# Attention scores from six part products, with two heads in 64-row tiles of TensorE

## The diff under test

Six of the nine part products are kept, which makes 48 rows a head, so that two heads fit into the 128 partitions, one in each half ("lane"): 48 rows of products, padding, and three rows for the negated maximum from row 61 of the lane. Query rows are written to DRAM in the order of parts 0 0 0 1 1 2 or the like, key rows to match; a part that occurs several times is broadcast by the store, and each part is stored when it is made. The scores of a unit run with heads 2p and 2p+1 in different lanes. Fills alternate between the lanes, with 61 rows each; the mask is added by two products of 64 rows. The ones rows are no longer loaded: all key rows are preset to one, query rows to zero.

```diff
-ROWS = 9 * DK
-TAIL = P - 3
-LOADED = 6 * 16
+ROWS = 6 * DK
+LANE = P // 2
+FILLED = LANE - 3
+HP = HG // 2
+PAIR_OF_ONES = 1.0 + 0x3F80 / 2.0 ** 23
+LOADED = 4 * 16
...
-                sp.wait_ge(pool_zero, 5)
-                sp.wait_ge(const_done, 2 + 2 * NG)
-                for g in range(NG):
-                    sp.dma_start(G.ka[TAIL:P, g, :, :], ones_row[:, :, :]).then_inc(G.ones_in, 16)
                 store_parts(sp, G, 0)
-                sp.wait_ge(G.ones_in, 16 * NG)
-                sp.wait_ge(G.parts_out[0][0], 16)
+                sp.wait_ge(G.padded, 2 * NG)
+                sp.wait_ge(G.parts_out[0][0], 48)
...
-                    for tile in (G.ka, G.qa):
-                        pool.memset(tile[64:P, g, :, :].rearrange("p h t -> p (h t)").bitcast(F32), 0.0).then_inc(const_done, 1)
+                    for tile, value in ((G.ka, PAIR_OF_ONES), (G.qa, 0.0)):
+                        pool.memset(tile[:, g, 0:HP, :].rearrange("p h t -> p (h t)").bitcast(F32), value).then_inc(G.padded, 1)
...
-                pool.memset(ones_row[:, :, :], 1.0).then_inc(pool_zero, 1)
...
+                dve.memset(G.eyes[:, :], 0.0).then_inc(mask_done, 1)
+                dve.wait_ge(mask_done, 1)
+                for lane in range(2):
+                    lanes, own = slice(LANE * lane, LANE * (lane + 1)), slice(LANE * lane, LANE * (lane + 1))
+                    dve.tensor_copy(G.eyes[lanes, LANE:P], G.ident[lanes, own]).then_inc(mask_done, 1)
+                dve.tensor_copy(G.mask_qk[LANE:P, 0:LANE], G.mask_qk[LANE:P, LANE:P]).then_inc(mask_done, 1)
+                dve.wait_ge(mask_done, 4)
+                dve.memset(G.mask_qk[LANE:P, LANE:P], NEG).then_inc(mask_done, 1)
...
 def store_parts(sp, G, c):
-    sp.wait_ge(G.lo_done, 2 * c + 1)
-    sp.dma_start(G.rows_d[0].rearrange("(a d) h t -> (d h) a t", a=3)[:, :, tokens], G.part[:, 0, :, c, :])\
-        .then_inc(G.parts_out[0][c], 16)
+    def store(i, part, blocks):
+        n = len(range(6)[blocks])
+        sp.dma_start(rows[i][:, blocks, tokens], G.part[:, i, part, c, :].unsqueeze(1).to_broadcast([P, n, CH]))\
+            .then_inc(G.parts_out[i][c], 16)
+
+    sp.wait_ge(G.hi_done, 2 * c + 1)
+    store(0, 0, slice(1, 4))
+    sp.wait_ge(G.hi_done, 2 * c + 2)
+    store(1, 0, slice(0, 5, 2))
+    sp.wait_ge(G.rest_done, 4 * c + 3)
+    store(0, 1, slice(0, 6, 5))
+    sp.wait_ge(G.rest_done, 4 * c + 4)
+    store(1, 1, slice(1, 6, 4))
...
+def load_rows(engine, G, i, g, tokens, landed):
+    for lane in range(2):
+        heads = slice(HG * g + lane, HG * (g + 1), 2)
+        engine.dma_start((G.qa, G.ka)[i][LANE * lane:LANE * lane + ROWS, g, 0:HP, tokens], G.rows_d[i][:, heads, tokens])\
+            .then_inc(landed, 16)
...
             for a in parts:
-                engine.dma_start(qa[TAIL + a:TAIL + a + 1, g, :, :].rearrange("o h (t c) -> o (h t) c", c=P),
-                                 neg_t[32 * a:32 * a + 32, :]).then_inc(neg_in, 16)
+                for lane in range(2):
+                    row, at = LANE * lane + FILLED + a, 32 * a + 16 * lane
+                    engine.dma_start(qa[row:row + 1, g, 0:HP, :].rearrange("o h (t c) -> o (h t) c", c=P),
+                                     neg_t[at:at + 16, :]).then_inc(neg_in, 16)
...
                         for h in range(heads):
-                            mm = pe.matmul(bank[:, nk * h:nk * (h + 1)], qa[0:TAIL, g, h0 + h, chunk(i, P)],
-                                           ka[0:TAIL, g, h0 + h, k0:k0 + nk], start=True, stop=True, skip_group_check=True)
+                            mm = pe.matmul(bank[:, nk * h:nk * (h + 1)], qa[rows, g, at + h, chunk(i, P)],
+                                           ka[rows, g, at + h, k0:k0 + nk], start=True, stop=True, skip_group_check=True)
                             if diagonal:
-                                mm = pe.matmul(bank[:, nk * (h + 1) - P:nk * (h + 1)], G.identb[:, :], G.mask_qk[:, :],
-                                               start=False, stop=True, skip_group_check=True)
+                                first = nk * (h + 1) - P
+                                pe.matmul(bank[:, first:first + P], G.eyes[lanes, LANE:LANE + P],
+                                          G.mask_qk[lanes, 0:P], start=False, stop=True, skip_group_check=True)
+                                mm = pe.matmul(bank[:, first + LANE:first + P], G.eyes[lanes, 0:P],
+                                               G.mask_qk[lanes, 0:LANE], start=False, stop=True, skip_group_check=True)
                         mm.then_inc(piece_psum, 1)
...
                     for k in range(2):
-                        mm = pe.matmul(score_bank[u % 2][:, k, 0:n], ka[:, g, 2 * p + k, chunk(j, P)],
-                                       qa[:, g, 2 * p + k, q0:q0 + n], start=True, stop=True)
+                        rows = slice(LANE * k, LANE * (k + 1))
+                        mm = pe.matmul(score_bank[u % 2][:, k, 0:n], ka[rows, g, p, chunk(j, P)],
+                                       qa[rows, g, p, q0:q0 + n], start=True, stop=True)
```

More of the change, by code:

```diff
@@ L145, in stage_front @@
         mag = m.sb("mag", [P, 2, 2])
-        ones_row = m.sb("ones_row", [3, HG, S], BF16)
         h = m.sb("h_attn", [P, T])
         rest = m.sb("rest", [P, 2, 2, CH])
-        part, lo_done = G.part, G.lo_done
+        part, lo_done, hi_done, rest_done = G.part, G.lo_done, G.hi_done, G.rest_done
         x_in = [mem.sem(f"x_in{c}") for c in range(NC)]
@@ L153, in stage_front @@
         pool_zero, const_done = mem.sem("pool_zero"), mem.sem("const_done")
-        centre_done = mem.sem("centre_done")
+        centre_done, mask_done = mem.sem("centre_done"), mem.sem("mask_done")
         silu_done = mem.sem("silu_done")
@@ L211, in _ @@
                 for g in range(NG):
[L212 to L214 removed]
+                    for tile, value in ((G.ka, PAIR_OF_ONES), (G.qa, 0.0)):
+                        pool.memset(tile[:, g, 0:HP, :].rearrange("p h t -> p (h t)").bitcast(F32), value).then_inc(G.padded, 1)
                 for k in range(2):
                     pool.memset(G.va_g[k][:, :, :, :], 0.0).then_inc(pool_zero, 1)
[L217 to L218 removed]
+                pool.wait_ge(pool_zero, 4)
                 for k in range(2):
@@ L253, in _ @@
                 act.activation(G.decay[:, :], G.bank[7][:, 4 * DECAY:4 * DECAY + 4], ACT.Exp).then_inc(wo_kept, 1)
-                act.wait_ge(G.parts_out[1][0], 32)
+                act.wait_ge(G.parts_out[1][0], 48)
+                act.wait_ge(G.padded, 2 * NG)
                 load_keys(act, G, 0, chunk(0), G.qk_in)
@@ L386, in store_parts @@
 def store_parts(sp, G, c):
-    tokens = chunk(c)
+    tokens, rows = chunk(c), [G.rows_d[i].rearrange("(a d) h t -> (d h) a t", a=6) for i in range(2)]
+    def store(i, part, blocks):
[10 more added lines that the diff above has]
+    store(1, 1, slice(1, 6, 4))
     sp.wait_ge(G.lo_done, 2 * c + 1)
-    sp.dma_start(G.rows_d[0].rearrange("(a d) h t -> (d h) a t", a=3)[:, :, tokens], G.part[:, 0, :, c, :])\
-        .then_inc(G.parts_out[0][c], 16)
+    store(0, 2, slice(4, 5))
     sp.wait_ge(G.lo_done, 2 * c + 2)
-    for at, n in ((0, 3), (3, 2)):
-        sp.dma_start(G.rows_d[1][DK * at:DK * (at + n)].rearrange("(a d) h t -> (d h) a t", a=n)[:, :, tokens],
-                     G.part[:, 1, 0:n, c, :]).then_inc(G.parts_out[1][c], 16)
+    store(1, 2, slice(3, 4))
+def load_rows(engine, G, i, g, tokens, landed):
[3 more added lines that the diff above has]
+            .then_inc(landed, 16)
 def load_queries(engine, G, g, tokens, landed):
-    for r in range(3):
-        engine.dma_start(G.qa[3 * DK * r:3 * DK * (r + 1), g, :, tokens], G.rows_d[0][:, HG * g:HG * g + HG, tokens])\
-            .then_inc(landed, 16)
+    load_rows(engine, G, 0, g, tokens, landed)
 def load_keys(engine, G, g, tokens, landed):
-    for r in range(3):
-        engine.dma_start(G.ka[3 * DK * r:3 * DK * (r + 1), g, :, tokens],
-                         G.rows_d[1][DK * r:DK * (r + 3), HG * g:HG * g + HG, tokens]).then_inc(landed, 16)
+    load_rows(engine, G, 1, g, tokens, landed)
 def stage_core(nc, G, A):
@@ L416, in stage_core @@
     SCALE = 1.0 / math.sqrt(DK)
-    FILLS = [(h, n, i, k0, min(CH, (i + 1) * P - k0), i if k0 == 0 else 4 + i)
+    FILLS = [(lane, at, n, i, k0, min(CH, (i + 1) * P - k0), i if k0 == 0 else 4 + i)
              for i in range(8) for k0 in range(0, (i + 1) * P, CH)
-             for n in [min(HG, CH // min(CH, (i + 1) * P - k0))] for h in range(0, HG, n)]
+             for n in [min(HP, CH // min(CH, (i + 1) * P - k0))] for at in range(0, HP, n) for lane in range(2)]
     NF = len(FILLS)
-    HALF = sum(i < 4 for _, _, i, _, _, _ in FILLS)
+    HALF = sum(f[3] < 4 for f in FILLS)
     BLOCKS = [(g, c) for g in range(NG - 2) for c in range(NC)] + [(g, c) for c in range(NC) for g in range(NG - 2, NG)]
@@ L443, in stage_core @@
     NTURN = len(TURNS)
```

(61 more changed lines are left out.)

1 line of the change is left out of this document (removed).

## The computation

```python
h = _layernorm(x) * (1 + ca) + sa
Q, K, V = split_heads(h @ WQ.T), split_heads(h @ WK.T), split_heads(h @ WV.T)   # 16 heads of 8
scores = jnp.einsum('bhqd,bhkd->bhqk', Q, K) / jnp.sqrt(8.0)
scores = jnp.where(causal, scores, NEG)
m = jnp.max(scores, axis=-1, keepdims=True)
e = jnp.exp(scores - m)
out = jnp.einsum('bhqk,bhkd->bhqd', e / jnp.sum(e, axis=-1, keepdims=True), V)
x = x + ga * (merge_heads(out) @ WO.T)
...   # then a mixture of experts, an RWKV layer and a second mixture
```

## The kernel as it stood

| | before |
|---|---|
| median time of 2 runs | 560.56 us (559.73 to 561.39) |
| profiled execution: its time, its span on core 0 | 560.95 us, 559.2 us |
| TensorE busy | 498.3 us (89%) in 2638 products |
| VectorE busy | 410.5 us (73%) |
| ScalarE busy | 334.3 us (60%) |
| GpSimd busy | 200.1 us (36%) |

### Profiler output for the unedited kernel

How to read it: one execution, slowest core, us unless ns; L and a number is a source line. 1 busy time by engine, 2 the same in 40 slices (tenths; PEclk the granted TensorE clock), 3 DMA queues, 4 the chain that set the end, 5 groups by cost and what they waited for, 6 DMA issues and landing times. The chain is left out here.

```text
span 559.2 us, 8086 instructions; the slowest of 8 cores (550.9 to 559.2 us)
## 1 busy us (share of the span) xinstructions
PE 498.3 (89%) x2638; PEld 336.0 (60%) x2638; DVE 410.5 (73%) x789; ACT 334.3 (60%) x630; POOL 200.1 (36%) x223
## 2 busy tenths in 40 slices
PE   7758999998999798889899999689999999998987
PEld 5554443433322466667578887477686686776975
DVE  3748989987917159879798898587787787787525
ACT  3210345665787787445556655576877977976454
POOL 9600202433525285504448997720410410000000
PEclk9888999999998989999999999999999999999999
DMA  4082055002022475089965400300001004000000
GB/s 119 8 234 72 16 108 133 12 12 67 15 64 66 92 144 124 10 136 152 325 204 159 131 1 1 121 22 0 6 1 57 0 6 94 0 1 2 1 1 9
DMA packets 27925, 38.15 MB, mean 68 GB/s; under 512 B 6466, under 2 KB 17840, under 8 KB 27440
## 3 DMA queue, kind: packets, MB, share of 16 engines
q1 hardware_dynamic: 26404, 35.99, 25.5%
q10 hardware_dynamic: 1480, 1.66, 1.2%
HBM read 33.85 MB, written 2.49 MB: 65 GB/s over the span
## 5 line engine op out<-in xcount | busy, mean ns | idle before, releaser
L938 ACT ACTIVATE pt<-psum 128x1024 f32<-128x1024 f32 (+3 forms) x96 | 75.8, 812 | 73.2 <-PE psum L797 72.1
L1050 DVE TENSOR_REDUCE part_max<-psum 128x1 f32<-128x512 f32 (+3 forms) x152 | 90.0, 655 | 18.2 <-PE psum L780 14.1
L997 ACT ACTIVATE va_g<-psum 128x512 f32<-128x512 f32 x66 | 39.4, 598 | 50.2 <-PE psum L874 45.3
L724 POOL TENSOR_SCALAR_AFFINE_SELECT pt<-pt 128x256 f32<-128x256 f32 x64 | 25.8, 407 | 104.5 <-ACT pt L938 104.2
L777 PE MATMUL psum<-ka,qa 125*128 125x512 bf16 (+3 forms) x192 | 56.6, 341 | 5.8 <-DMA ka<-rows_k 3.0
L872 PE MATMUL psum<-h_hi,moe_hi 128*128 128x512 f32 x132 | 53.7, 407 | 3.7 <-ACT va_g L997 3.7
L128 PE MATMUL psum<-ident,centre 128*128 128x128 f32 x370 | 48.2, 287 | 6.3 <-DVE identb L302 4.1
L873 PE MATMUL psum<-h_hi,moe_lo 128*128 128x512 f32 x132 | 52.5, 398 | 0.0
L874 PE MATMUL psum<-h_lo,moe_hi 128*128 128x512 f32 x132 | 52.1, 395 | 0.0
L128 PEld LDWEIGHTS psum<-ident,centre 128*128 128x128 f32 x370 | 46.9, 203 | 8.6 <-POOL ka L213 4.0
L797 PE MATMUL psum<-qa,ka 128*128 128x512 bf16 (+3 forms) x192 | 47.4, 334 | 4.5 <-DMA qa<-neg_t 2.3
(11 more groups left out here) (310 smaller groups left out, 1136.6 us busy)
## 6 DMA issues: line engine op xcount, KB each, us to landing
qa<-comb_rows SPq DMA_DIRECT2D x32, 256.0 KB, 7.3
ka<-comb_rows SPq DMA_DIRECT2D x32, 256.0 KB, 8.2
moe_raw<-in_moe_w SPq DMA_DIRECT2D x33, 192.0 KB, 3.3
wt_c<-in_channel_w SPq DMA_DIRECT2D x4, 512.0 KB, 3.6
qa<-rows_q SPq DMA_DIRECT2D x9, 192.0 KB
ka<-rows_k SPq DMA_DIRECT2D x9, 192.0 KB
part_od<-acc SPq DMA_DIRECT2D x16, 64.0 KB, 2.1
wmod<-in_L_wmod ACTq DMA_DIRECT2D x2, 384.0 KB, 7.0
```

Of the source, the lines that this page charges most:

```text
L938: act.activation(pt[:, u % 4, :, 0:n], score_bank[u % 2][:, :, 0:n], ACT.Exp, scale=SCALE)\
L997: act.activation(sg[n % 2], gate_bank[n % 2][:, :], ACT.Silu).then_inc(silu_done, 1)
L1050: dve.tensor_reduce(part_max[:, h0:h0 + heads, slot], bank_of("fill", f)[:, 0:heads * nk].rearrange("p (h n) -> p h n", h=heads), AX_X, AL ...
```

## A guess before measuring

A chain was taken to bound the kernel up to 40 us, then the running maxima on VectorE to about 154 us, with TensorE nearly as full. The terms 3 + 2 + 5 - 1 = 9 us gave about 551.5 us, range 543 to 559.

## Timing with the edit

New time over old: 1.0112, so slower.

The changed kernel took 566.61 us (median of 11 runs) where the kernel before took 560.58 us (10 runs): a ratio of 1.0112, 95% interval 1.0094 to 1.013. It is slower by 1.1%, outside the predicted range and on the other side of no change. The profiled execution took 565.62 us, with a span of 563.9 us on core 0. (Some runs of the later experiments were disturbed; ratios leave those out, plain medians do not.)

The account below looks back on a forecast made before the run.

Parts of the forecast that it names:

- The front: Up to 40 us, a chain to the first fill: 3 us won from GpSimd's memsets, 2 us from earlier stores.
- the memset that is dropped: Front: GpSimd's 3.50 us memset of the ones row goes, the eight before it are halved; 3 us won.
- storing the parts early: Front: traffic starts some 3 us earlier and loads shrink, but stores grow by half; 2 us won.
- The middle: From 40 to about 154 us, bound by the running maxima: 5 us won from waits, 1 us lost on reductions.
- VectorE's waits: Middle: 13.7 us of VectorE waiting, put down to mask products and fills; 5 us of it won.
- eight more reductions: Middle: VectorE reduces the same columns with eight more reductions; about 1 us lost.
- twice as many small transfers for the negated maxima: Middle: named as standing against the gain, beside a second mask product on 105 diagonals; no size of its own.
- Side by side: Middle: if both heads of a score pair run together in their row tiles, half of 32.8 us of score products can go.
- The rival that the prediction named: Middle: row tiles run in turn, 23 us of added mask products ahead of maxima; about 580 us; slower by over 2%: 0.07.

## Looking back

### Why the prediction was wrong

**The main cause.** Forecast was about 551.5 us, 9 us faster; the changed kernel took 566.61 us, 6 us slower. The main cause is that the change sends the negated maxima in six transfers a round where there were three, because a row now lies in two lanes (halves of the 128 partitions). At the third round of maxima one queue issues them for 4.18 us (1.82 before), the first score that needs them waits 2.33 us (0.47 before), TensorE stands still with all its fills (the products that VectorE reduces to maxima) behind that score, VectorE is idle for 2.54 us, and 3.4 to 6.8 us at half clock (1.2 in place of 2.4 GHz) follow. With one transfer for the row of both lanes, three a round again, and nothing else altered, first score to last reduction fell from 100.6 to 95.3 us (medians of the cores) and the whole from 1.0112 to 0.9943 (0.989 to 0.9996) of the kernel before, each on its own chip. With six transfers put into the kernel before, the same stretch grew from 95.0 to 99.3 us.

**The front: right in kind, and in size by itself.** Forecast: 3 us from the memset that is dropped and 2 us from storing the parts early. Put into the kernel before by themselves, the two took 560.39 to 555.12 us, 5.3 us; the first fill came 4.95 us earlier. In the changed kernel it came 3.45 us earlier (medians of the cores); what the other 1.5 us went to was not separated.

**The middle: the step that failed.** For the stretch from first score to last reduction the prediction counted 5 us won from VectorE's waits, less 1 us for eight more reductions, and named "twice as many small transfers for the negated maxima" without giving them a term in the sum. Measured: 5.6 us lost. The transfers, with the half clock that follows them, account for 5.3 of them. The waits before the change already showed scores waiting for these transfers (2.3 us in two waits on core 0): it was a path with no slack, and doubling the issue time on it was priced at nothing.

**Side by side: true, and worth less than counted.** Products of the two lanes do run together. Timeline of the changed kernel, core 0 (fill L797, score L821):

```profile
89.22 0.39 PE L797 MATMUL psum<-ka,qa 61*128 61x512 bf16 x1
89.22 0.33 PE L821 MATMUL psum<-qa,ka 64*128 64x384 bf16 x1
89.39 0.38 PE L797 MATMUL psum<-ka,qa 61*128 61x512 bf16 x1
89.44 0.32 PE L821 MATMUL psum<-qa,ka 64*128 64x384 bf16 x1
```

Fill and score start together, and so do about half of the pairs of scores: of those with 512 columns at full clock on core 0, 20 of 38 start within 60 ns of one another in the changed kernel; in the kernel before all 44 start 215 ns or more apart. With three transfers a round in both, two cores that had no half clock took 93.2 and 93.3 us from first score to last reduction with row tiles; with fills, masks and scores all on 125 or 128 rows it was 96.55 us (median). So the tiles are worth 3.3 us at full clock. Set against the 95.0 us of the kernel before, that leaves 1.8 us won at best, where the prediction counted 4: the 5 us from VectorE's waits were too many even without the transfers. The rival that the prediction named (tiles one after the other, added mask products in full ahead of the maxima, 580 us) is not what made it slower: all added products together left 1.8 us (96.55 us against 94.75 us with only the front changed).

**The clock: missed altogether.** Between first fill and first score only fills and masks are at work, and in the changed kernel all of that stretch (16.1 of 16.15 us, median; 11.7 and 12.0 us on two cores) ran at 1.2 GHz; with the same number of products on 125 and 128 rows 2.5 to 2.9 us did, and it took 13.85 to 14.2 us. That is 2 us lost. What a half clock costs later can be read between the cores of the changed kernel: from the second to the third round, three cores without half clock took 27.09 us and five with 3.4 us of it 28.6 to 28.7 us, against 26.86 us before. With three transfers a round, where the cores had 0 to 12 us at half clock between first score and last reduction, the row tiles' gain of 3.3 us was still cut to 1.2 us (95.3 against 96.55 us, medians). The first theory after the result, that this clock was the whole loss, fell: with every product on all rows and the clock back, but six transfers, the stretch still took 99.95 us.

From 32 to 40 us the engine was busy 7.89 of 8.00 us with 61-row fills (the changed kernel, core 0) and was granted 0.50; with every product on all rows (core 4 of the run with three transfers) it was busy 6.30 of 8.00 us and was granted 1.00. The Trainium skill, "TensorE: Matmul & The Clock Gate", section "What's actually happening", says that the clock is set by how busy the engine has been of late. Here the busier stretch had the lower clock, and the measurement decides. (Part of the busy time is the slow clock itself: 57 products kept the engine busy for 7.89 us at half clock, 60 for 6.30 us at full clock.)

**Still open.** What the row tiles give with the clock held up from the first fill on was not measured: a kernel that keeps both lanes of the fills at work all the time was not tried, since in the middle the kernel uses all its banks of PSUM (three for fills, four for scores, one for outputs). Behind the last reduction another 1.8 us are lost, 1.4 of them in the products of the experts (156.9 to 158.3 us); no run separates the cause, and before the change that stretch already differs by 6 us between cores (154.0 to 160.1 us).

### What to carry to other kernels

When a layout splits a row in two, count the transfers that feed the next step: a queue issued these small ones at about 0.7 us each (six of 4 KB in 4.18 us; before, three of 8 KB in 1.82 us), and where the trace already shows a wait for them, more of them lengthen it (here from 0.47 to 2.33 us); a strided destination can write both halves with one. Price a change that puts fewer rows on TensorE at both clocks, and look at the granted clock of the stretch before trusting durations from the old trace. If products of different tilings alternate, expect changes of tiling to end the overlap of weight load and product: with one mask product on 128 rows between fills on 61, the weight loads waited 15.9 us in 60 waits.

### What the runs showed of the hardware

- Between first fill and first score TensorE ran 16.1 us at half clock with fills on 61 rows, 5.1 us with fills on 125 rows and the same number of products, 8.3 us when a product in the other lane was added behind each fill on 61 rows (medians of the cores).
- A mask product over 128 rows between 61-row fills cost more than two over 64 rows: 1.0348 against 1.0112 of the time of the kernel before, with 15.9 us of waiting ahead of its weight loads in 60 waits. The Trainium skill, "TensorEngine Tiling (Array Packing)", section "Key Properties", says that tiles work in parallel and that a change of tiling mode drains the engine. The trace agrees with both: a fill and a score in different lanes start together at 89.22 us, and the 60 waits are at the change of tiling.
- A stop of TensorE of 2.3 us, ahead of the score that needs the third round of maxima, was followed by 3.4 to 6.8 us at half clock. From the second to the third round, 3.4 us at half clock cost up to 1.6 us (28.65 against 27.09 us).
